# Channel-outermost q and k with one transfer per slot, and a new order at the head and the end of the scan

## The chip, the cores and the metric

The kernel runs on the eight cores of one Trainium2 chip. Each core handles two of the 16 images, and no core waits for another. The metric is the device time of the slowest core in microseconds (us), as the median of several runs. The engines of a core are named here as in the profile: PE is TensorE, DVE VectorE, ACT ScalarE, POOL GpSimd, SP SyncE, which here only issues transfers (its queue is SPq).

## The reference

Two layers follow one another, each with a residual. The first is a convolution with three selective scans (over the image, its left-right and its up-down mirror), the second is a neighbourhood attention with three branches of two heads of 16 channels, whose windows are 3, 5 and 7 wide at dilations 1, 2 and 3.

```
x = x + L0(gn(x)); x = x + L1(gn(x))          # gn: group norm, 32 groups
# L0, for each of x, x[..., ::-1], x[..., ::-1, :]:
h  = conv3x3(xi) + conv1_b ; xn = ln(h as 1024 tokens of 32 channels)
xz = xn @ in_proj.T ; xm, z = split(xz)
xc = silu(convd_b + sum over k of shifted xm * convd_w[:, k])       # 4 taps
dt, Bm, Cm = split(xc @ x_proj.T) ; dt = softplus(dt @ dt_proj.T + b)
h_t = exp(dt_t * A) * h_(t-1) + dt_t * x_t * B_t ; y_t = h_t . C_t   # 64 x 16 states
y  = (y + xc * D) * silu(z) ; out = y @ out_proj.T + skip * xn
# then the three are joined to 96 channels, ln, proj
# L1: qkv = x @ qkv_w.T + qkv_b, 96 channels per q, k, v = 3 branches x 2 heads x 16
attn = softmax(q * 0.25 . k[neighbours] + rpb) ; y = attn . v[neighbours]
out  = concat(y of the branches) @ proj.T + proj_b
```

## The kernel before

**Stages.** From 0 to about 57 us a core loads weights, normalises the images and convolves image 0. Then come 48 scan tiles, T = 0 to 47: six units U (two images times three mirrors), each of eight tiles of 8 channels times 16 states on 128 partitions and 1024 tokens. They end at about 275 us. From there to 298 us stand the last sums, image 0's q and k and image 1's layer norm; image 0's 25 attention pairs run from 298 to 342 us, image 1's from 346 to 390 us. A pair is a block of queries with its block of keys, for both heads.

**One list per engine.** `schedule()` (L143) writes out the order of the work by hand: `put` appends items to every engine's list, `at(slot, ...)` hangs items behind a scan tile or an attention pair, on the PE in that slot and on the others one slot later (or in the same one with `lag=0`). Each engine then walks through its list in order; an item that waits holds up all behind it on its engine. Semaphores join the engines.

**A scan tile.** PE spreads the unit's dt over the 128 rows (`decay`, L1034 to L1053) and its dt times x (`input`, L1015 to L1033). ACT takes exp of the first (`tile`), DVE multiplies the second by B (`tile`, L1534 to L1551) and runs the scan (`scan`, L1558), POOL multiplies by C (`scan`, L1681 to L1702) and PE sums over states (`sum`, L1054 to L1071). From tile 3 (DIRECT) on, the spread reads `stack`, in which dt and dt x stand as three bf16 parts (hi, mid, lo), 96 rows deep. A unit's parts are made by ACT (`hi`, `mid`), POOL or DVE (`rest` at L772, `lo` at L778), and SP moves them with four transfers of 192 KB (`stack`, L851 to L860). Tiles 0 to 2 read the raw values (L902).

**Work beside the scan.** Image 1's convolution (`conv`, L940 to L959; products at L955; its mean, variance and `xhat`, L1486 to L1493) is spread over slots 0 to 10; its mirrors (`flip`) follow. `xn4` (L828 to L840) loads four shifted copies of a mirror's tokens (512 KB), which `in_x` (L993 to L999) multiplies. One unit's `in_x`, `in_z` and the loads for the next are thus due in set slots. ACT's `silu` needs another table than `ln` and `exp`, so two table loads stand around it.

**q and k.** ACT and POOL order the normalised image into `xg`: raster for branch 0, four parity classes for branch 1 (`order` 0 and 1, L1325 to L1336), nine classes for branch 2 (`order` 2). `qk` (L1101 to L1108) forms half an image of q or k by three products of 32 columns, which PE runs side by side in column groups. ACT adds the bias and scales (L1339), and splits into hi and mid (`ahi` L1344, `amid` L1350); `arest` (L759) and `alo` (L763) stand on POOL for q and on DVE for k. Channels are in order branch, 16 channels, head after a reordering on POOL (L1655 to L1658), so each of 12 slots of `qk_st` (16 partitions) takes three transfers of 64 KB (`qk_load`, L875 to L888). The scores of pair 0 of an image wait for all of them:

```
QK_LOADS = 2 * SLOTS * NBR                                          # L54
pe.wait_ge(qk_loaded, 16 * QK_LOADS * (I + 1))                      # score, pair 0
for br in range(NBR):                                               # qk_load
    sp.dma_start(qk_st[I][slot * HD:(slot + 1) * HD, f, br * HEADS:(br + 1) * HEADS, :],
                 parts[rows_of(br), f, m, :]).then_inc(qk_loaded, 16)
```

Image 0's first products stand in the last unit's slots 5 to 7, its k's second half beside the last sums; image 1's stand behind pairs 6, 8, 10 and 12 of image 0, with q first. While the loads run, PE works on image 1's layer norm (`center` L1082, `var2` L1086, `proj` L1090, on ACT at L1314 and L1319) and on the first `values` (L1109 to L1116), which read image 0's `xg`.

Of the kernel before, what the change touches and what calls it, by code (L numbers as in the profile page):

```python
# [53 lines left out]
QK_LOADS = 2 * SLOTS * NBR  # L54
# [88 lines left out]
def schedule():  # L143
# [109 lines left out]
    for T in range(NTILES):  # L253
# [167 lines left out]
def program(nc, io, out_dram, planes, parts_dram, bc_dram):  # L421
    ctx = ExitStack()
    with ctx:
# [14 lines left out]
        qk_w = w["qk"].rearrange("p (f c) -> p f c", f=2)  # L438
# [33 lines left out]
        qk = early[:, NBR * L:(NBR + 2) * L].rearrange("p (f l) -> p f l", f=2)  # L472

# [166 lines left out]
        qk_turned = raw_tile(C, 2, C)  # L640
        qkv_b = raw_tile(C, 2)
# [13 lines left out]


# [124 lines left out]
        def _(sp):  # L781
# [9 lines left out]
            for b in range(NBR):  # L791
                sp.dma_start(qkv_b[rows_of(b)], io["weights"][WEIGHT_AT["qkv_b"]][rows_of(b), 0:2].rearrange("(h d) f -> d h f", h=HEADS)).then_inc(rest_loaded, 16)
# [1038 lines left out]
```

## Time and profile before

| | |
|---|---|
| median of three runs | 391.79 us (391.55 to 392.58) |
| the profiled execution | 392.33 us, with a span of 390.5 us on its slowest core |
| spans of the eight cores | 382.3 to 390.5 us |
| mean granted clock of PE on that core | 0.847 |
| busy over the span | PE 74%, DVE 72%, ACT 54%, POOL 50% |

A row of a timeline gives the start, the duration, the engine, the line in the kernel, the operation, the tile written and read, the count of joined instructions and, in brackets, the idle time before it and what ended it. A row of a stretch gives for each engine its busy time and count, then PE's granted clock as a share of full speed, the share of the 16 DMA engines and what they moved. The three operations on 128 by 1024 values, L1551, L1558 and L1702, are the tile's two on DVE and its one on POOL.

### The profile page before, as it was taken

The page shows a single profiled execution, that of the slowest core. Times are in us where ns is not written, and L with a number is a line of the kernel's source. Part 1 is how long each engine was busy: PE and PEld are TensorE (multiplying, and loading weights), DVE is VectorE, ACT ScalarE, POOL GpSimd, SP SyncE. Part 2 cuts the span into 40 slices and gives each one's busy share as a digit, 9 for nine tenths or more (in the row PEclk, how much of TensorE's full clock was granted, in tenths as well). Part 3 has the DMA queues.
Part 4 walks back from the last instruction along what each step waited for, and adds up shares of the span by engine and source line. Part 5 has one row for each costly group of instructions (what it writes and reads, how often), then busy time and mean ns, then how long its engine had stood idle before and what let it go on. Part 6 is the DMA issues. An engine that isn't in the chain of part 4 may idle for free.

```text
span 390.5 us, 4852 instructions; the slowest of 8 cores (382.3 to 390.5 us)
## 1 busy us (share of the span) xinstructions
PE 288.5 (74%) x1508; PEld 115.0 (29%) x1508; DVE 280.4 (72%) x525; ACT 212.5 (54%) x450; POOL 195.5 (50%) x177
## 2 busy tenths in 40 slices
PE   1899998697654685767884875589864698957884
PEld 1433232231100110110110121112344367845662
DVE  4324168477999259999999998998632457837884
ACT  1114565337856455485565463265532868847691
POOL 2200014274669236885775676685711746524460
PEclk9999999779985577896799899557995589968999
DMA  7569650662008403430250062000341004310101
GB/s 193 127 60 84 78 99 0 159 145 81 0 16 161 132 2 51 112 94 0 68 136 0 14 132 57 0 1 0 90 106 48 2 13 100 96 39 3 42 3 40
DMA packets 17163, 25.22 MB, mean 65 GB/s; under 512 B 3918, under 2 KB 11296, under 8 KB 17138
## 3 DMA queue, kind: packets, MB, share of 16 engines
q1 hardware_dynamic: 16994, 24.52, 29.5%
q10 hardware_dynamic: 144, 0.39, 0.4%
q8 instruction: 12, 0.20, 0.2%
q14 instruction: 13, 0.11, 0.1%
HBM read 11.92 MB, written 3.57 MB: 40 GB/s over the span
## 4 chain that ended last, share of the span: by engine, by line
PE 31%; DVE 22%; issue 14%; SPq 12%; DMA 10%; ACT 6%; POOL 2%; ACTq 0%; DVEq 0%; POOLq 0%
SPq L887 11%; DVE hs L1558 9%; PE psum L955 8%; DVE hs L1551 5%; DMA xn<-xseq 3%; PE psum L1052 2%; DMA stack<-part 2%; PE psum L1173 2%; PE psum L1150 2%; PE psum L978 2%; PE psum L1069 2%; PE psum L1032 2%; ACT arena L1186 2%; DVE stack L1602 2%; PE psum L998 1%
## 5 line engine op out<-in xcount | busy, mean ns | idle before, releaser
L1702 POOL TENSOR_TENSOR hs<-hs,arena 128x1024 f32<-128x1024 f32 x47 | 111.4, 2370 | 73.2 <-DVE hs L1558 30.3
L1558 DVE TENSOR_TENSOR_SCAN hs<-psum,hs 128x1024 f32<-128x1024 f32 x48 | 109.2, 2278 | 0.0
L1186 ACT ACTIVATE psum<-psum,a_col 128x1024 f32<-128x1024 f32 x48 | 52.0, 1084 | 77.0 <-PE psum L1052 72.5
L1551 DVE TENSOR_TENSOR hs<-psum,arena 128x1024 f32<-128x1024 f32 x48 | 58.2, 1212 | 28.1 <-PE psum L1032 21.9
L1729 POOL TENSOR_TENSOR stack<-stack,rden 128x384 f32<-128x384 f32 (+4 forms) x50 | 34.9, 699 | 47.7 <-DVE rden L1609 47.7
L1052 PE MATMUL psum<-stack,pick_dt 96*128 96x512 bf16 x90 | 33.4, 460 | 25.3 <-DVE hs L1558 25.3
L1186 ACT ACTIVATE stack<-stack,mx 128x192 f32<-128x192 f32 (+4 forms) x100 | 41.3, 417 | 19.0 <-DVE mx L1602 19.0
L1032 PE MATMUL psum<-stack,pick_dt 96*128 96x512 bf16 x90 | 34.3, 470 | 15.7 <-DVE hs L1551 10.8
L955 PE MATMUL psum<-early 96*96 96x512 f32 x72 | 38.5, 676 | 1.9 <-DVE early L1473 1.9
L1602 DVE CUSTOM_DVE_ANT_0 stack<-psum,bias 128x192 f32<-128x192 f32 (+4 forms) x100 | 27.1, 308 | 16.8 <-PE psum L1132 16.2
L1069 PE MATMUL psum<-hs,consts 128*32 128x512 f32 x192 | 34.0, 770 | 2.1 <-ACT early L1186 1.0
L1150 PE MATMUL psum<-consts,stack 128*96 128x128 f32 (+4 forms) x164 | 29.5, 301 | 2.2 <-POOL stack L1729 0.7
L717 DVE COPY xz<-psum 96x512 f32<-96x512 f32 (+1 forms) x32 | 21.8, 681 | 6.1 <-PE psum L1150 5.8
L1052 PEld LDWEIGHTS psum<-stack,pick_dt 96*128 96x128 bf16 x90 | 6.3, 103 | 61.0 <-DVE hs L1558 44.5
L1032 PEld LDWEIGHTS psum<-stack,pick_dt 96*128 96x128 bf16 x90 | 6.5, 105 | 55.2 <-DVE hs L1551 30.2
L772 POOL TENSOR_TENSOR hs<-hs,part 128x512 f32<-128x512 f32 x1 | 1.2, 1156 | 42.1 <-ACT part L1186 42.1
L1150 PEld LDWEIGHTS psum<-consts,stack 128*96 128x96 f32 (+4 forms) x164 | 19.7, 145 | 4.2 <-POOL stack L1729 2.4
L955 PEld LDWEIGHTS psum<-early 96*96 96x96 f32 x72 | 12.6, 186 | 23.5 <-issue 21.2
L1186 ACT ACTIVATION_READ_ACCUMULATOR stack<-stack,mx 128x1 f32 (+3 forms) x100 | 19.1, 191 | 0.0
L1186 ACT ACTIVATE part<-arena 128x512 bf16<-128x512 f32 x20 | 12.1, 624 | 11.1 <-DVE arena L1529 5.5
L1116 PEld LDWEIGHTS psum<-wts,early 96*80 96x80 f32 (+4 forms) x164 | 16.7, 178 | 3.3 <-ACT arena L1186 1.4
L1116 PE MATMUL psum<-wts,early 96*80 96x32 f32 (+4 forms) x164 | 17.0, 257 | 0.9 <-ACT arena L1186 0.9
(174 smaller groups left out, 472.1 us busy)
## 6 DMA issues: line engine op xcount, KB each, us to landing
arena<-bc_scratch SPq DMA_DIRECT2D x10, 512.0 KB
stack<-part SPq DMA_DIRECT2D x24, 192.0 KB, 3.3
qk_st<-parts SPq DMA_DIRECT2D x36, 64.0 KB, 2.2
hs<-parts SPq DMA_DIRECT2D x36, 64.0 KB, 2.2
xn<-xseq SPq DMA_DIRECT2D x4, 512.0 KB, 7.3
xin<-in_x SPq DMA_DIRECT2D x2, 384.0 KB, 6.9
out<-xin SPq DMA_DIRECT2D x4, 192.0 KB, 2.1
plane_scratch<-plane_scratch SPq DMA_DIRECT2D x2, 332.8 KB
```

What stands on the lines that cost most here:

```text
L887: sp.dma_start(qk_st[I][slot * HD:(slot + 1) * HD, f, br * HEADS:(br + 1) * HEADS, :], parts[rows_of(br), f, m, :]).then_inc(qk_loaded, 16)
L955: i = nc.tensor.matmul(conv_ps[I][h][0:C, :], conv_w[:, tap, :], xpad[:, I, y0 + h * H // 2:y0 + (h + 1) * H // 2, x0:x0 + W], start=tap = ...
L1032: i = nc.tensor.matmul(dx_ps[:, columns(h)], pick_dt[:, t // 2, :], stack[:, v, 1, 2 * h + t % 2, :], start=True, stop=True)
L1052: i = nc.tensor.matmul(dt_ps[T % 2][:, columns(h)], pick_dt[:, t // 2, :], stack[:, U % 2, 0, 2 * h + t % 2, :], start=True, stop=True)
L1069: i = nc.tensor.matmul(y_ps[o:o + CB, :], sum_states[:, m, :], hs[:, (U * TILES + 2 * m + g) % RING, columns(h)], start=m == 0, stop=m == ...
L1150: m = nc.tensor.transpose(pt_ps[0:nk, bank(I, p), o:o + nq], sc[0:nq, ring(I, p), h, at:at + nk], ident[0:nq, 0:nq])
L1186: return nc.scalar.activation(out, in_, func, **k)
L1551: tt(hs[:, T % RING, :], dx_ps, bc[:, v, 0, :], ALU.mult).then_inc(u_done, 1)
L1558: nc.vector.tensor_tensor_scan(state, dt_ps[T % 2], state, 0.0, ALU.mult, ALU.add).then_inc(scan_done, 1)
L1602: nc.vector.tensor_tensor_reduce(sc[0:nq, r, h, 0:nk], s_ps[0:nq, bank(I, p), h * SEG:h * SEG + nk], bias(br, i, h), -1.0, 3e38, ALU.add, ...
L1702: tt(state, state, bc[:, v, 1, :], ALU.mult).then_inc(hc_done, 1)
L1729: tt(e, e, rden[0:nq, r, :].rearrange("p (h o) -> p h o", o=1).to_broadcast([nq, HEADS, nk]), ALU.mult).then_inc(norm_done, 1)
```

## The change

**q and k.** Their channels are put in order 16 channels, branch, head, so that one slot is 16 partitions of 12 KB in one transfer of 192 KB, and an image has 12 loads instead of 36. A tile `turn`, the identity with its columns reordered (three POOL copies), replaces the seven copies on POOL, and the bias is turned by one small product, so that three small loads go. A new item `turn_qk` on POOL at slot 35 writes the turned k weights and three q weights that are zero outside their branch's columns (three memsets, six copies). Half of k is then one 96-wide product on the raster `xg`, which waits for branch 0's order alone; half of q is three accumulating 96-wide products, one per branch. k now stands in raster order in every branch, and the scores read it with steps of 2 or 3 tokens in branches 1 and 2 (`positions`).

**Head.** `mid` and `lo` of unit 0 stand ahead of image 0's `bc 0 3` on ACT and ahead of scan 0's product on POOL, and `stack 0` follows at once. DVE runs scan 2 ahead of tile 3. The second half of image 1's convolution takes three taps in each of slots 1 to 3 (before: 2, 2, 2 and 3 in slots 1 to 4); `var 1 0` moves from slot 1 to 2, `xhat 1 0` from 3 to 4, `var 1 1` from 8 to 5, `xhat 1 1` from 10 to 7. The flips of image 1 move from slots 11 to 13 to 8 to 10, `xn4 3` from 11 to 8, `xn4 4` from 11 to 12. `in_x 2` with its ACT work moves one slot ahead, with silu for units 0 and 1. The residuals move back to slots 16 and 18.

**End of the scan.** k's two halves move to the last unit's slots 4 and 5, its hi part to slot 6 and its first load to slot 7. q's halves stand on PE before and after the last sum, and q's parts behind them. For image 1, k comes first, behind pairs 6 and 8, and q behind pairs 10 and 12.

```diff
-QK_LOADS = 2 * SLOTS * NBR
+QK_LOADS = 2 * SLOTS
...
+    if what == "k" and br:
+        v = x.rearrange("p (h w) -> p h w", h=H)
+        if br == 1:
+            c, t = divmod(i, 2)
+            first = c // 2 + 2 * 6 * t
+            return v[:, first:first + 2 * KROWS1 - 1:2, c % 2::2]
+        a, b = CLASS2[i][:2]
+        return v[:, a::3, b::3]
...
-    at(0, ("bc", 0, 3), ("mid", 0, 0), ("mid", 0, 1), ("sp_exp", 1), ("sp_log", 1), ("lo", 0, 1), ("stack", 0), lag=0)
+    at(0, ("stack", 0), ("bc", 0, 3), ("sp_exp", 1), ("sp_log", 1), lag=0)
...
+            x_at = first + 5 - (n == 2)
...
-            at(first + 6, ("silu_table",), *(("silu_z", U) for U in ((0,), (1, 2), (3, 4), (5,))[n - 2]), lag=0)
-            at(first + 5, ("in_x", n))
-            at(first + 6, ("ln_table",), lag=0)
+            at(x_at + 1, ("silu_table",), *(("silu_z", U) for U in ((0, 1), (2,), (3, 4), (5,))[n - 2]), lag=0)
+            at(x_at, ("in_x", n))
+            at(x_at + 1, ("ln_table",), lag=0)
...
-            at(max(first - 6, 11), ("xn4", n), lag=0)
+            at((8, 12, 18)[n - 3], ("xn4", n), lag=0)
...
-    at(1, ("var", 1, 0))
-    at(3, ("xhat", 1, 0), lag=0)
+    at(2, ("var", 1, 0))
+    at(4, ("xhat", 1, 0), lag=0)
     for n in range(3):
-        at(1 + n, conv(1, 1, 2 * n, 2 * n + 2))
-    at(4, conv(1, 1, 6, 9))
+        at(1 + n, conv(1, 1, 3 * n, 3 * n + 3))
...
-    at(8, ("var", 1, 1))
-    at(10, ("xhat", 1, 1), lag=0)
+    at(5, ("var", 1, 1))
+    at(7, ("xhat", 1, 1), lag=0)
-    at(8, ("residual", 0), lag=0)
-    at(12, ("residual", 1), lag=0)
+    at(16, ("residual", 0), lag=0)
+    at(18, ("residual", 1), lag=0)
...
-        at(11 + br, ("flip", 1, br, None), lag=0)
+        at(8 + br, ("flip", 1, br, None), lag=0)
+    at(35, ("turn_qk",), lag=0)
...
-    at(slot(5, 5), ("qk", 0, 0, 0))
-    at(slot(5, 6), ("qk", 0, 0, 1))
-    at(slot(5, 7), ("ahi", 0, 0), lag=0)
-    at(slot(5, 7), ("qk", 0, 1, 0))
+    for n in range(2):
+        at(slot(5, 4 + n), ("qk", 0, 1, n))
+    at(slot(5, 6), ("ahi", 0, 1), lag=0)
+    at(slot(5, 7), ("qk_load", 0, 1, 0), lag=0)
...
+        if T == DIRECT:
+            put(("scan", *divmod(T - 1, TILES)))
         put(("tile", U, t))
         if T == 0:
-            put(("rest", 0, 1), ("scan", 0, 0))
-        elif T > 1:
+            put(("rest", 0, 1), ("mid", 0, 0), ("mid", 0, 1), ("lo", 0, 1), ("scan", 0, 0))
+        elif T > 1 and T != DIRECT:
             put(("scan", *divmod(T - 1, TILES)))
...
-    put(("sum", last, TAPS - 2), ("qk", 0, 1, 1), ("sum", last, TAPS - 1), ("gate", last), ("qk_load", 0, 0, 0),
-        ("ahi", 0, 1), ("arest", 0, 0), ("arest", 0, 1), ("amid", 0, 0), ("qk_load", 0, 1, 0), ("amid", 0, 1),
-        ("out", 1, 0), ("out", 1, 1), ("alo", 0, 0), ("alo", 0, 1), ("zero", 1), *(("qk_load", 0, f, m) for m in (1, 2) for f in range(2)))
+    put(("sum", last, TAPS - 2), ("arest", 0, 1), ("qk", 0, 0, 0), ("sum", last, TAPS - 1), ("qk", 0, 0, 1),
+        ("ahi", 0, 0), ("arest", 0, 0), ("amid", 0, 1), ("qk_load", 0, 0, 0), ("amid", 0, 0), ("gate", last),
+        ("out", 1, 0), ("out", 1, 1), ("alo", 0, 1), ("alo", 0, 0), ("zero", 1), *(("qk_load", 0, f, m) for m in (1, 2) for f in (1, 0)))
...
-        at(pair(0, 6 + 2 * n), ("qk", 1, *divmod(n, 2)))
-    for f, first in enumerate((9, 13)):
+        at(pair(0, 6 + 2 * n), ("qk", 1, 1 - n // 2, n % 2))
+    for f, first in ((1, 9), (0, 13)):
...
-    for n, f, m in ((12, 0, 0), (13, 0, 1), (15, 1, 0), (15, 0, 2), (17, 1, 1), (17, 1, 2)):
+    for n, f, m in ((11, 1, 0), (13, 1, 1), (14, 1, 2), (15, 0, 0), (17, 0, 1), (17, 0, 2)):
...
+                    if U >= 4:
                         read_of(sp, ("in_z", U - 2))
+                        read_of(sp, ("in_x", U - 2))
...
-                        for br in range(NBR):
-                            sp.dma_start(qk_st[I][slot * HD:(slot + 1) * HD, f, br * HEADS:(br + 1) * HEADS, :],
-                                         parts[rows_of(br), f, m, :]).then_inc(qk_loaded, 16)
+                        sp.dma_start(qk_st[I][slot * HD:(slot + 1) * HD, f, :, :], parts[:, f, m, :]).then_inc(qk_loaded, 16)
...
-                    pe.wait_ge(xg_done, 2 * (I + 1))
-                    pe.wait_ge(select_done, 3)
-                    pe.wait_ge(xg_done2, len(CLASS2) * (I + 1))
-                    for br in range(NBR):
-                        i = nc.tensor.matmul(front[rows_of(br), :], qk_w[:, f, rows_of(br)], xg[:, br, columns(h)], start=True, stop=True)
+                    pe.wait_ge(turn_done, 2)
+                    pe.wait_ge(xg_done, 2 * I + 1 + (f == 0))
+                    if f == 0:
+                        pe.wait_ge(xg_done2, len(CLASS2) * (I + 1))
+                    if f:
+                        i = nc.tensor.matmul(front[0:C, :], k_turned, xg[:, 0, columns(h)], start=True, stop=True)
+                    else:
+                        for br in range(NBR):
+                            i = nc.tensor.matmul(front[0:C, :], q_turned[br], xg[:, br, columns(h)], start=br == 0, stop=br == NBR - 1)
...
+                elif name == "turn_qk":
+                    read_of(pool, ("in_z", UNITS - 1))
+                    for b in range(NBR):
+                        m = nc.gpsimd.memset(q_turned[b], 0.0)
+                    m.then_inc(turn_done, 1)
+                    pool.wait_ge(turn_done, 1)
+                    for b in range(NBR):
+                        nc.gpsimd.tensor_copy(turned(k_turned)[:, :, b, :], qk_w[:, 1, b, :, :])
+                        m = nc.gpsimd.tensor_copy(turned(q_turned[b])[:, :, b, :], qk_w[:, 0, b, :, :])
+                    m.then_inc(turn_done, 1)
```

## Rows read from the trace of the kernel before

**Rows 1.** The page's part 4: the chain that ended last, by line.

```profile
SPq L887 11%; DVE hs L1558 9%; PE psum L955 8%; DVE hs L1551 5%; DMA xn<-xseq 3%; PE psum L1052 2%; DMA stack<-part 2%; PE psum L1173 2%; PE psum L1150 2%; PE psum L978 2%; PE psum L1069 2%; PE psum L1032 2%; ACT arena L1186 2%; DVE stack L1602 2%; PE psum L998 1%
```

**Rows 2.** Stretches: busy us by engine; last granted clock, DMA share, GB/s.

```profile
57.00:99.00 42.00, 34.45 (x98) 10.43 (x97) 29.90 (x23) 21.23 (x29) 19.45 (x11) 0.88 0.37 90
...
122.00:144.00 22.00, 14.74 (x38) 3.26 (x34) 10.94 (x8) 10.80 (x12) 10.67 (x9) 0.55 0.38 94
...
144.00:232.00 88.00, 62.12 (x233) 12.42 (x234) 87.58 (x68) 51.69 (x68) 61.58 (x36) 0.86 0.26 62
```

**Rows 3.** Timeline of VectorE: tiles 3, 6 and 8.

```profile
75.02 1.22 DVE L1551 TENSOR_TENSOR hs<-psum,arena 128x1024 f32<-128x1024 f32 x1 [5.63 <-PE psum L1032]
...
92.35 1.23 DVE L1551 TENSOR_TENSOR hs<-psum,arena 128x1024 f32<-128x1024 f32 x1 [2.60 <-PE psum L1069]
...
99.00 1.20 DVE L1551 TENSOR_TENSOR hs<-psum,arena 128x1024 f32<-128x1024 f32 x1
```

**Rows 4.** Timelines of all engines and of the queue around stack 0.

```profile
58.13 0.68 DVE L772 TENSOR_TENSOR hs<-hs,part 128x512 f32<-128x512 f32 x1
...
61.21 1.14 ACT L1186 ACTIVATE part<-hs 128x512 bf16<-128x512 f32 x2
...
67.62 1.15 POOL L778 TENSOR_TENSOR part<-hs,part 128x512 bf16<-128x512 f32 x1
...
68.80 2.67 SPq L860 DMA_DIRECT2D stack<-part  x4
...
66.93 1.07 PE L966 MATMUL psum<-sq,consts 96*96 96x512 f32 x2 [1.59 <-ACT early L1186]
...
69.65 1.13 PE L902 MATMUL psum<-hs,qk_st 64*128 64x512 f32 x4
...
73.97 1.01 PE L1032 MATMUL psum<-stack,pick_dt 96*128 96x512 bf16 x2 [3.19 <-DMA stack<-part]
```

**Rows 5.** Timelines of SyncE's queue, TensorE, VectorE around in_x 3.

```profile
116.35 7.08 SPq L840 DMA_DIRECT2D xn<-xseq  x2
...
129.00 1.98 PE L998 MATMUL psum<-xn,in_xw 128*64 128x512 f32 x4 [5.50 <-DMA xn<-xseq]
...
134.54 1.23 DVE L1551 TENSOR_TENSOR hs<-psum,arena 128x1024 f32<-128x1024 f32 x1 [7.00 <-PE psum L1032]
```

**Rows 6.** Timeline of TensorE: 96-wide conv products, and a packed k product.

```profile
74.77 3.62 PE L955 MATMUL psum<-early 96*96 96x512 f32 x4
...
85.55 2.74 PE L955 MATMUL psum<-early 96*96 96x512 f32 x6
...
268.31 1.06 PE L1107 MATMUL psum<-early,wts 96*32 96x512 f32 x6
```

**Rows 7.** Timelines of four engines, last scan's product to first score.

```profile
274.06 1.33 DVE L1562 TENSOR_TENSOR hs<-hs,arena 128x1024 f32<-128x1024 f32 x1
...
281.87 1.08 ACT L1186 ACTIVATE sq<-psum 96x512 f32<-96x512 f32 x2 [2.30 <-DVE parts L763]
...
278.54 2.14 POOL L763 TENSOR_TENSOR parts<-rest,parts 96x1024 bf16<-96x1024 f32 x1 [1.17 <-ACT parts L1186]
...
298.09 0.77 PE L1132 MATMUL psum<-qk_st 96*128 96x192 bf16 x4 [8.22 <-DMA qk_st<-parts]
```

**Rows 8.** Image 0's q and k loads: SyncE's queue, and a tenth microsecond.

```profile
272.75 23.65 SPq L887 DMA_DIRECT2D qk_st<-parts  x36
...
284.50:284.60 0.10, 0.10 (x5) 0.10 (x3) 0.00 (x0) 0.10 (x1) 0.00 (x0) 1.00 1.18 266
```

**Rows 9.** Timeline of TensorE at image 1's first q product and first score.

```profile
310.34 1.93 PE L1107 MATMUL psum<-early,wts 96*32 96x512 f32 x6 [3.14 <-POOL early L747]
...
345.87 0.50 PE L1132 MATMUL psum<-hs 96*128 96x192 bf16 x2 [4.49 <-DMA hs<-parts]
```

**Rows 10.** Costliest groups of ScalarE by shape: copies into xg, 298 to 390.

```profile
L1186 ACT ACTIVATE early<-xin,small 96x256 f32<-96x256 f32 x4 | 2.1, 614 | 0.0
...
L1186 ACT ACTIVATE early<-xin,small 96x1024 f32<-96x1024 f32 x1 | 1.2, 1241 | 0.0
```

More of the change, by code:

```diff
@@ L437, in program @@
         out_w = w["out"].rearrange("p (h c) -> p h c", h=2)
-        qk_w = w["qk"].rearrange("p (f c) -> p f c", f=2)
+        qk_w = w["qk"].rearrange("p (f b h d) -> p f b d h", f=2, b=NBR, h=HEADS)
+        q_last = sb("q_turned", [C, C])
         v_w = w["v"].rearrange("p (b c) -> p b c", b=NBR)
@@ L472, in program @@
         qk = early[:, NBR * L:(NBR + 2) * L].rearrange("p (f l) -> p f l", f=2)
+        k_turned = early[:, (NBR + 2) * L:(NBR + 2) * L + C]
+        at_in = WEIGHT_AT["in_x"][1].start
+        q_turned = [wts[0:C, at_in + n * C:at_in + (n + 1) * C] for n in range(2)] + [q_last[:, :]]
         xn4 = sb("xn4", [128, 2, L])
@@ L538, in program @@
         select_done = sem("select_done")
+        turn_done = sem("turn_done")
         conv_b_done = sem("conv_b_done")
@@ L639, in program @@
         select = raw_tile(128, DIRECT, 128)
-        qk_turned = raw_tile(C, 2, C)
-        qkv_b = raw_tile(C, 2)
+        turn = raw_tile(C, C)
         bc_w0 = raw_tile(128, 2 * 128).rearrange("p (n o s) -> p n o s", n=2, o=D8)
@@ L654, in need, with turned @@
                 eng.wait_ge(s, value)
+        def turned(x):
+            return x.rearrange("p (d b h) -> p d b h", b=NBR, h=HEADS)
+        ident_by = ident[0:C, 0:C].rearrange("p (b h d) -> p b d h", b=NBR, h=HEADS)
         def sm(I, n, k=1):
@@ L790, in _ @@
                     sp.dma_start(dst[rows_of(U)], io["weights"][WEIGHT_AT[name]].rearrange("(c t) o -> c t o", t=TAPS)).then_inc(rest_loaded, 16)
-            for b in range(NBR):
-                sp.dma_start(qkv_b[rows_of(b)], io["weights"][WEIGHT_AT["qkv_b"]][rows_of(b), 0:2].rearrange("(h d) f -> d h f", h=HEADS)).then_inc(rest_loaded, 16)
             for U in range(2):
@@ L923, in _ @@
                 elif name == "join_weights":
-                    pe.wait_ge(rest_loaded, 16 * 11)
+                    pe.wait_ge(rest_loaded, 16 * 8)
                     for h in range(2):
@@ L929, in _ @@
                     nc.tensor.matmul(y_ps[0:C, 129:130], w["o"], w["qkv_b"][:, 2:3], start=True, stop=True)
+                    pe.wait_ge(select_done, 2)
+                    nc.tensor.matmul(y_ps[0:C, 130:132], turn, w["qkv_b"][:, 0:2], start=True, stop=True)
                     pe.wait_ge(proj_scaled, 1)
@@ L1433, in join_weights @@
             def join_weights():
-                dve.wait_ge(rest_loaded, 16 * 11)
+                dve.wait_ge(rest_loaded, 16 * 8)
                 nc.vector.tensor_copy(pick_dt[:, :, :].rearrange("p k c -> p (k c)"), rest[:, 0:TAPS * 128])
@@ L1438, in join_weights @@
                 tt(in_x0, in_x0, taps0, ALU.mult)
-                nc.vector.tensor_scalar(q_b[:, 0:1], qkv_b[:, 0:1], HD ** -0.5, None, ALU.mult)
-                nc.vector.tensor_copy(q_b[:, 1:2], qkv_b[:, 1:2])
                 nc.vector.tensor_scalar(d_diag[:, :], ident, w["d_par"], None, ALU.mult)
@@ L1443, in join_weights @@
                 nc.vector.tensor_copy(dt_w[:, :], y_ps[:, 0:128])
+                nc.vector.tensor_scalar(q_b[:, 0:1], y_ps[0:C, 130:131], HD ** -0.5, None, ALU.mult)
+                nc.vector.tensor_copy(q_b[:, 1:2], y_ps[0:C, 131:132])
                 tt(proj_b[:, :], y_ps[0:C, 128:129], w["proj_b"], ALU.add)
@@ L1651, in _ @@
                     pool.wait_ge(select_done, 1)
-                    for f in range(2):
-                        for b in range(NBR):
-                            src = qk_w[:, f, rows_of(b)].rearrange("p (h d) -> p d h", h=HEADS)
-                            m = nc.gpsimd.tensor_copy(qk_turned[:, f, rows_of(b)].rearrange("p (d h) -> p d h", h=HEADS), src)
+                    for b in range(NBR):
+                        m = nc.gpsimd.tensor_copy(turned(turn)[:, :, b, :], ident_by[:, b, :, :])
                     m.then_inc(select_done, 1)
-                    pool.wait_ge(select_done, 2)
-                    nc.gpsimd.tensor_copy(qk_w, qk_turned).then_inc(select_done, 1)
+                elif name == "turn_qk":
[4 more added lines that the diff above has]
+                    pool.wait_ge(turn_done, 1)
+                    for b in range(NBR):
+                        nc.gpsimd.tensor_copy(turned(k_turned)[:, :, b, :], qk_w[:, 1, b, :, :])
+                        m = nc.gpsimd.tensor_copy(turned(q_turned[b])[:, :, b, :], qk_w[:, 0, b, :, :])
+                    m.then_inc(turn_done, 1)
                 elif name == "rest" and by_pool(item):
```

## The prediction, made before the changed kernel ran

> **What bounds the kernel now.** I read the chain of waits first: its largest line is not arithmetic but SyncE's queue issuing the q and k loads, 11% of the span, and behind it stand the two scan lines of DVE, the transfers of `xn4` and `stack`, and many small shares of PE [rows 1]. So I went through the span by stretch. From 144 to 232 us DVE is busy for 87.6 of 88 us: nothing but less DVE work can shorten that, and the change takes none away. The 42 us before 99 us hold 29.9 us of DVE work, and the 22 us from 122 to 144 us only 10.9, at a granted clock of 0.55, nearly all at 1.2 GHz [rows 2]. The change therefore pays, or not, in the gaps: the head, the stretch around 129 us, the end of the scan, and the start of image 1's pairs. All four are waits whose releaser the trace names: DVE waits 5.63 us for tile 3 and 2.60 for tile 6 [rows 3], PE 3.19 for the first stack [rows 4] and 5.50 for `xn4 3` [rows 5], 8.22 for image 0's loads [rows 7] and 4.49 for image 1's [rows 9].
>
> **Head.** `stack 0` is issued at 68.80, when POOL has finished `lo 0 1` at 67.62 plus 1.15; PE gets it 5.17 us later, at 73.97. The last input of that chain is `rest 0 1`, done on DVE at 58.13 + 0.68 = 58.8. In the new order one `mid` (0.57, half of the row of two) and one `lo` (1.15) follow directly, so the issue moves to 58.8 + 0.57 + 1.15, with a little for the handovers 60.7, and the landing to 65.8 [rows 4]. That is 8 us earlier, but not 8 us of gain, since PE is late next. In front of the decay of tile 2 (69.65) it lacks the variance product with its wait (1.07 + 1.59) and has one more conv product (0.91, a third of a row at 2.4 GHz [rows 6]): 69.65 − 2.66 + 0.91 = 67.9. It takes 1.13, ACT's exp 1.1, and scan 2, which now stands ahead of tile 3, about 2.2 (an undisturbed tile with its scan takes (99.00 − 92.35)/2 = 3.33, of which the multiplication is 1.2 [rows 3]). So tile 3 starts at 72.4 instead of 75.02. From there DVE needs five tiles of 3.33 and some 2.5 for four smaller operations (`rest`, `lo` and two `xhat`, 0.6 each), which puts tile 8 at 91.5; for PE, which must fit six conv products into slots 2 and 3, I add 0.8. Tile 8 then starts at 92.3 instead of 99.00, and one of the `xhat` (0.6) no longer stands behind it: **−7.3**. The ends: 0 if PE falls to the lower clock (a conv product is then 1.81, half of the row of two [rows 6]; six are 5.4 us dearer, and the sum and `in_x 2` with them), and −8.2 if DVE never waits.
>
> **xn4.** Today `xn4 3` is issued at 116.35 behind the flips, and PE waits 5.50 for it, until 129.00; that wait is most of the 7.00 for which DVE waits at tile 15 [rows 5]. With the flips and the load three slots (some 10 us) earlier it lands before `in_x 3` is due, as long as `xhat 1 1`, moved up with them, is on time. SP's queue is walked in order, so `bc_store 2` and `bc_load 2` now stand behind the wait for the flip; they are due two units later. **−5.5**, ends 0 and −7.0 (the whole of DVE's wait). Behind tile 16 DVE has no gaps to give back [rows 2]; `turn_qk` costs nothing there: POOL has 26 of the 88 us free, and its nine small operations are each below the 1.15 of a 128 by 512 one [rows 4]. If a scan product were due just then, it costs up to 1 us. The bias's extra product and the three loads less, both at the start, I put at nothing: that stage waits for convolution, ends ±0.3.
>
> **End of the scan.** The two k products in slots 4 and 5 stand in front of the last tiles: a 96-wide product is 0.91, at the lower clock 1.81 [rows 6], of which I let 1.0 reach the end (0 to 2). The last scan's product, done at 274.06 + 1.33 = 275.4 [rows 7], moves to 276.4. Then the last sum, 1.0, and the second half of q, three times 0.91: 280.1. ACT's bias and hi, at 0.57 per 512 columns [rows 4], end at 281.8; `arest` on POOL (2.14 [rows 7]) at 284.0; `amid` at 285.1. `center`, queued behind it on ACT, goes from 281.87 to 285.1: **+3.2**, and with it all of image 1's layer norm. Today PE is through with that at 298.09 − 8.22 = 289.9 and waits for loads [rows 7]; now it is through at 293.1. What must land by then: k's hi goes out before 277, and from 281.8 nine transfers of 192 KB follow. Today's 36 take 23.65 us, 0.657 each [rows 8], and between them the 16 engines are idle: while one flows it moves 266 GB/s in a tenth of a microsecond [rows 8]. At that pace 192 KB are 0.75 us; nine are 7 us, and the last parts (`alo`, 2.14 behind `amid`) set the end, near 290. So PE, not the loads, ends last: the first score moves from 298.09 to 293.1, **−5.0**. Ends: +1.4 (below) and −7.
>
> **Image 0's pairs.** The k product no longer waits 3.14 for POOL's class order [rows 9]: −3.1. The packed half of q, 1.06, becomes 2.7 [rows 6], twice 1.7 more, of which 2.1 on the path, as PE is the busier engine there. The scores' strided k: the nearest row is ACT's, where four strided copies of 256 columns take 2.46 and one contiguous of 1024 takes 1.24 [rows 10]; but these are four instructions against one, so most of it is starting cost. If the factor of 2 held on PE, 34 strided products of 0.25 [rows 9] would gain 8.5 us per image; I take 1.0, the end nearer to nothing, because the conv products too read windows of a padded image, and 0.91 is no slower than the 1.06 of the packed, contiguous product [rows 6]. Together **0.0**, ends −3 and +12.
>
> **Image 1's start.** Its loads now begin at pair 11, with k, and the last six at pairs 15 to 17, some 14 us before PE is ready; at 0.75 each they land in time, and the 4.49 [rows 9] goes: **−4.5**. What is late next is the first softmax on an empty pipeline, which is there today.
>
> **The sum.** −7.3 − 5.5 − 5.0 + 0.0 − 4.5 = −22.3. Against the profiled execution (392.33, span 390.5, so 1.8 around it) that is 370.0; this execution stands 0.5 over the median of 391.79, so 369.5 for the median.
>
> **Rivals.** (1) The transfers into 16 partitions don't get faster: 192 KB take three times 0.657 = 1.97 us. Nine from 281.8 end at 299.5, and the first score moves by +1.4 instead of −5.0; image 1's twelve, from 317.4 (298.1 + 11 pairs of 1.76), end at 341, just in time. The time is 369.5 + 6.4 = 376. For it speaks that the destination is one narrow strip; against it that today's 64 KB into the same strip reach 266 GB/s [rows 8]. The Trainium skill, "SBUF — State Buffer", section "Door 1: The DMA port swizzle", says that a DMA's bandwidth depends on how many of the 16 ports its partitions reach; by its map 16 adjacent partitions reach four, an estimate of 109 GB/s from its 435, or 1.8 us for 192 KB, and the sum by it would be 375. The tenth of a microsecond speaks against this rule here, if its bytes were landing and not only read.
>
> (2) PE in the head is granted the lower clock or is short of room, and the head and `xn4` give half: 369.5 + 6.4 = 376. For it: the row of four conv records at 74.77 is at half speed [rows 6], and the moved steps have to fit. Against it: it is slow just after the wait of 3.19 [rows 4], which goes.
>
> (3) The strided scores or q products weigh on the pairs: a quarter of the 17 us plus q's full 3.4 instead of 2.1, some +5.5: 375.
>
> (4) Slower: a transfer of 192 KB takes over 2.74 us. With t for one, image 0's score moves by 281.8 + 9t − 298.1, image 1's by 317.4 + 12t − 345.9, and 21t = 44.8 + 12.8 gives break-even at 2.74 us; at 3.0 the time is 391.8 − 12.8 + 10.7 + 7.5 = 397. The issue of four `stack` transfers of the same size and their landing take 5.17 [rows 4], 1.3 each, against it.
>
> **How the numbers follow.** Forecast 0.50; (1) 0.22, (2) 0.18, (3) 0.06, (4) 0.04. The likeliest is 369.5. The lower end, 361, takes the better ends of the head, `xn4`, score and pairs; the upper, 381, holds (1) to (3) singly and nearly (1) and (2) together, 382. A measurement of this kernel can tell about 0.3% (1.2 us) from no change. Faster by more: the first four but for the corner where (1), (2) and (3) meet, 0.94; within it 0.02; slower 0.04.
>
> **What would show it.** Right: tile 3 near 72 and tile 8 near 92 us; no DMA wait at `in_x 3`; twelve issues instead of thirty-six at the q and k loads; PE starting image 0's first score from its own queue near 280 (293.1 − 12.8); no wait at image 1's first score; scores' mean near 0.25. Wrong: landing of a 192 KB load over 2 us behind its predecessor (1); conv products at 1.8 after tile 3 (2); scores or q products at double length (3).

## The result, and the profile after

The changed kernel took **375.99 us** (375.00 to 376.82, four runs) against 392.19 for the kernel before in the same comparison; the ratio is 0.9581, with a 95% interval of 0.9542 to 0.9619. The forecast was 369.5 in a range of 361 to 381. So the direction and the range held, but 6.5 us of the expected 22.3 are missing, and the sum hides misses in both directions. Some executions run in a slower state of the chip, whatever the kernel: the ratios and their intervals leave them out, the medians hold them (one run each of the experiments on `xn4 3` and on both edits).

To see where, I cut both profiled executions at five places of the timelines (the multiplication of tiles 0, 8, 16 and 47 on DVE, and PE's first score of each image) and took the mean over the eight cores, since the slowest core is number 6 before and number 5 after, and the start differs by up to 2.5 us from core to core.

| us, mean of eight cores | before | after | change | forecast |
|---|---|---|---|---|
| start to tile 0 | 57.2 | 57.5 | +0.3 | 0 |
| tile 0 to tile 8 | 41.4 | 40.0 | **−1.4** | −6.7 |
| tile 8 to tile 16 | 41.8 | 33.3 | **−8.5** | −6.1 (0.6 of the head, 5.5) |
| tile 16 to tile 47 | 125.0 | 124.5 | −0.5 | +1.0 (k's products) |
| tile 47 to image 0's first score | 29.4 | 29.5 | **+0.1** | −6.0 (of them 1.0 for k's shift) |
| first score to image 1's first score | 47.4 | 41.9 | −5.5 | −4.5 |
| the rest | 44.8 | 43.8 | −1.0 | 0 |

The page's part 4 of the changed kernel, the chain that ended last, by engine and by line, answers to [rows 1]:

```profile
PE 42%; DVE 25%; issue 18%; DMA 7%; ACT 4%; POOL 3%; ACTq 0%; DVEq 0%; SPq 0%; POOLq 0%
DVE hs L1586 10%; PE psum L979 10%; DVE hs L1579 5%; PE psum L1178 3%; DMA qk_st<-parts 3%; PE psum L1201 3%; PE psum L1144 3%; PE psum L1135 2%; DMA stack<-part 2%; PE psum L1093 2%; PE psum L1076 2%; PE psum L1160 2%; PE psum L1002 2%; DMA xin<-in_x 2%; PE psum L1056 2%
```

The queue's 11% are gone from the list, as the engines' line says too (SPq 0%). But what took their place is not PE alone: `DMA qk_st<-parts` stands there with 3%, which is some 11 us. The loads are still waited for, now as transfers and not as issues.

**The head.** The timeline of DVE, core 5, tiles 3, 5, 6, 7 and 8, answers to [rows 3]; tile 0 is 1.97 us later on this core than on the one shown before.

```profile
74.49 1.20 DVE L1579 TENSOR_TENSOR hs<-psum,arena 128x1024 f32<-128x1024 f32 x1
...
82.02 1.23 DVE L1579 TENSOR_TENSOR hs<-psum,arena 128x1024 f32<-128x1024 f32 x1 [1.53 <-PE psum L1056]
...
87.46 1.23 DVE L1579 TENSOR_TENSOR hs<-psum,arena 128x1024 f32<-128x1024 f32 x1 [1.44 <-PE psum L1093]
...
94.66 1.22 DVE L1579 TENSOR_TENSOR hs<-psum,arena 128x1024 f32<-128x1024 f32 x1 [3.78 <-PE psum L1056]
...
98.58 1.21 DVE L1579 TENSOR_TENSOR hs<-psum,arena 128x1024 f32<-128x1024 f32 x1
```

The wait of 5.63 for tile 3 is gone: it starts right behind scan 2, at 74.49 − 1.97 = 72.5, where 72.4 was expected. Then waits return, and the largest is new: 3.78 us for tile 7, whose input PE makes late. PE's timeline says what it was doing:

```profile
71.05 0.61 PE L1056 MATMUL psum<-stack,pick_dt 96*128 96x512 bf16 x2
...
84.28 1.08 PE L1022 MATMUL psum<-xn,in_xw 128*64 128x512 f32 x4 [2.30 <-ACT xz L1214]
...
90.11 2.00 PE L990 MATMUL psum<-sq,consts 96*96 96x512 f32 x2 [2.79 <-ACT xz L1214]
...
94.03 0.60 PE L1056 MATMUL psum<-stack,pick_dt 96*128 96x512 bf16 x2
```

The input of tile 3 (71.05) no longer waits for a transfer, against the 3.19 of [rows 4]. The input of tile 7 is the one at 94.03, and PE's list has it behind `var 1 1` (L990), which waited 2.79 for ACT. ACT's timeline shows why:

```profile
85.93 1.09 ACT L1214 ACTIVATE psum<-psum,a_col 128x1024 f32<-128x1024 f32 x1 [0.56 <-PE psum L1076]
87.04 1.28 ACT L1232 ACT_TABLE_LOAD   x1
88.33 1.15 ACT L1214 ACTIVATE xz<-xz 128x512 f32<-128x512 f32 x2
89.39 0.67 ACT L1214 ACTIVATE xz<-psum,wts 128x512 f32<-128x512 f32 x1
```

ACT did the exp of tile 5, then the table load of 1.28, silu for two units (1.15), and only then the copy of `in_x 2` that frees the accumulator which `var 1 1` writes. In the kernel before `var 1 1` stood three slots behind `in_x 2`; the change put it straight behind.

**xn4.** SyncE's queue, and then PE at the first product of `in_x 3`, answer to [rows 5]:

```profile
103.91 0.60 SPq L864 DMA_DIRECT2D xn<-xseq  x1
```

```profile
122.42 1.98 PE L1022 MATMUL psum<-xn,in_xw 128*64 128x512 f32 x4
```

The load goes out 12 us earlier and PE finds it there: no wait in brackets. It lands 6.0 us after its issue. In the kernel before, the same load stood right behind two of 512 KB (`bc_load`, issued from 115.02) and took 12.5 us, from 116.35 to 128.86; at 6.0 it would have landed at 122.4, ahead of PE, which came for it at 123.5 (an estimate; the loads beside it were not tried apart from the late issue). In the changed kernel it is `xn4 4`, issued at 116.35, that takes 14.3 us, and nothing is due on it yet.

**The end of the scan.** PE's timeline from k's second half (L1132) and the second half of q (L1135) to the first score, against [rows 6, 7]:

```profile
253.99 1.10 PE L1132 MATMUL psum<-early 96*96 96x512 f32 x2 [0.68 <-ACT early L1214]
...
266.11 1.96 PE L1135 MATMUL psum<-early,wts 96*96 96x512 f32 x4
267.90 1.02 PE L1135 MATMUL psum<-early,q_turned 96*96 96x512 f32 x2
...
279.73 2.41 PE L1144 MATMUL psum<-wts,early 96*80 96x32 f32 x32
287.57 0.77 PE L1160 MATMUL psum<-qk_st 96*128 96x192 bf16 x4 [5.43 <-DMA qk_st<-parts]
```

Half of k takes 1.10, half of q 1.96 and 1.02 joined rows, some 2.8. PE is through with image 1's norm and the first `values` at 279.73 + 2.41 = 282.1, which is 24.1 behind the start of tile 47 (258.08); before it was 21.4. That is +2.6 counted from tile 47, where the forecast had +2.2 (its 3.2 less the 1.0 by which tile 47 was to be later). And then it waits 5.43 for loads. The loads' line, with the durations of the issues in ns and the times from issue to landing, and the stretches in which they flow (last the share of the 16 DMA engines, and GB/s), against [rows 8]:

```profile
L910 SPq DMA_DIRECT2D qk_st<-parts x12: 577/588/623, 258.4 to 276.3; - x12
...
DMA to landing us min/median/max: 4.0/6.2/11.3
```

```profile
272.00:274.00 2.00, 2.00 (x11) 0.94 (x10) 2.00 (x2) 1.02 (x1) 0.95 (x1) 1.00 1.03 182
274.00:278.00 4.00, 4.00 (x33) 2.91 (x31) 0.03 (x1) 3.06 (x7) 3.33 (x4) 1.00 1.08 122
278.00:282.00 4.00, 4.00 (x38) 2.92 (x37) 2.62 (x4) 1.05 (x2) 1.26 (x1) 1.00 1.07 125
282.00:286.00 4.00, 0.14 (x2) 0.03 (x1) 1.24 (x3) 0.59 (x1) 0.00 (x0) 0.84 0.91 103
```

An issue costs 0.59 us, so all are out by 276.9, about when the forecast had the last one landed (near 290, less the 12.8 us saved before); but a landing takes up to 11.3 us. From 272 on the 16 engines are busy for the whole time, and after a start at 182 they move 122 to 125 GB/s: nine loads of 196.6 kB in 13.7 us, or 1.5 us each, twice the 0.75 of the forecast.

**The pairs.** Scores by shape (count, then busy us and mean ns): image 0's of branch 0 (192 columns), image 1's of branch 1 (160 columns, in steps of 2 tokens now) and of branch 2 (110 columns, in steps of 3). Then image 1's two in the kernel before, and PE at image 1's first score, which answers to [rows 9]:

```profile
L1160 PE MATMUL psum<-qk_st 96*128 96x192 bf16 x16 | 3.2, 287 | 6.3 <-DMA qk_st<-parts 5.4 <-DVE mx L1630 0.8
...
L1160 PE MATMUL psum<-hs 96*128 96x160 bf16 x16 | 2.7, 253 | 0.0
...
L1160 PE MATMUL psum<-hs 96*110 96x110 bf16 x8 | 1.4, 261 | 1.0 <-DVE mx L1630 0.8
```

```profile
L1132 PE MATMUL psum<-hs 96*128 96x160 bf16 x16 | 2.6, 248 | 0.0
...
L1132 PE MATMUL psum<-hs 96*110 96x110 bf16 x8 | 1.2, 234 | 1.1 <-DVE mx L1602 0.9
```

```profile
328.61 0.34 PE L1160 MATMUL psum<-hs 96*128 96x192 bf16 x2
```

Branch 0's k was contiguous before and is so now; only the other two branches can show what the steps cost. Steps of 2 cost next to nothing (253 for 248 ns), steps of 3 some tenth (261 for 234). Over all eight cores the 34 strided scores of an image take 0.1 us more in image 0 and 0.4 in image 1, less than the 1.0 of the forecast. Image 1's first score has no wait ahead of it.

### The profile page after: what moved, and what is told of

Read it like the earlier page. It is cut to its first block, busy times and chain, and to the rows that moved or that the text cites. A ratio compares the mean times of both kernels' runs of the same rounds, so it can differ in the third digit from the quotient of the medians.

```text
span 373.8 us, 4774 instructions; the slowest of 8 cores (366.8 to 373.8 us)
## 1 busy us (share of the span) xinstructions
PE 288.0 (77%) x1494; PEld 117.9 (32%) x1494; DVE 281.8 (75%) x525; ACT 212.5 (57%) x450; POOL 195.4 (52%) x182
## 4 chain that ended last, share of the span: by engine, by line
PE 42%; DVE 25%; issue 18%; DMA 7%; ACT 4%; POOL 3%; ACTq 0%; DVEq 0%; SPq 0%; POOLq 0%
DVE hs L1586 10%; PE psum L979 10%; DVE hs L1579 5%; PE psum L1178 3%; DMA qk_st<-parts 3%; PE psum L1201 3%; PE psum L1144 3%; PE psum L1135 2%; DMA stack<-part 2%; PE psum L1093 2%; PE psum L1076 2%; PE psum L1160 2%; PE psum L1002 2%; DMA xin<-in_x 2%; PE psum L1056 2%
## 5 line engine op out<-in xcount | busy, mean ns | idle before, releaser
L1076 PE MATMUL psum<-stack,pick_dt 96*128 96x512 bf16 x90 | 32.1, 444 | 24.6 <-DVE hs L1586 24.6
L1056 PE MATMUL psum<-stack,pick_dt 96*128 96x512 bf16 x90 | 31.6, 438 | 14.3 <-DVE hs L1579 13.3
L979 PE MATMUL psum<-early 96*96 96x512 f32 x72 | 36.7, 653 | 1.9 <-DVE early L1501 1.9
L1093 PE MATMUL psum<-hs,consts 128*32 128x512 f32 x192 | 33.2, 771 | 1.7 <-POOL hs L1735 0.8
L1178 PE MATMUL psum<-consts,stack 128*96 128x128 f32 (+4 forms) x164 | 27.8, 287 | 1.7 <-POOL stack L1762 0.7
L1178 PEld LDWEIGHTS psum<-consts,stack 128*96 128x96 f32 (+4 forms) x164 | 18.9, 139 | 3.8 <-issue 1.9
L979 PEld LDWEIGHTS psum<-early 96*96 96x96 f32 x72 | 11.8, 175 | 22.4 <-issue 20.4
```

The costliest lines, as they stand in the source:

```text
L979: i = nc.tensor.matmul(conv_ps[I][h][0:C, :], conv_w[:, tap, :], xpad[:, I, y0 + h * H // 2:y0 + (h + 1) * H // 2, x0:x0 + W], start=tap = ...
L1056: i = nc.tensor.matmul(dx_ps[:, columns(h)], pick_dt[:, t // 2, :], stack[:, v, 1, 2 * h + t % 2, :], start=True, stop=True)
L1076: i = nc.tensor.matmul(dt_ps[T % 2][:, columns(h)], pick_dt[:, t // 2, :], stack[:, U % 2, 0, 2 * h + t % 2, :], start=True, stop=True)
L1093: i = nc.tensor.matmul(y_ps[o:o + CB, :], sum_states[:, m, :], hs[:, (U * TILES + 2 * m + g) % RING, columns(h)], start=m == 0, stop=m == ...
L1178: m = nc.tensor.transpose(pt_ps[0:nk, bank(I, p), o:o + nq], sc[0:nq, ring(I, p), h, at:at + nk], ident[0:nq, 0:nq])
```

## The experiments

The edits are made in the changed kernel unless another is named. The theory at this point: two losses stand apart from each other, the narrow destination of the loads behind the scan, and `var 1 1`'s place in the head.

**Spread channels.** A slot's 16 channels go to every sixth partition.

```diff
-sp.dma_start(qk_st[I][slot * HD:(slot + 1) * HD, f, :, :], parts[:, f, m, :])
+sp.dma_start(qk_st[I][slot::SLOTS, f, :, :], parts[:, f, m, :])
```

> The changed kernel, but a slot's 16 channels go to every sixth of the 96 partitions instead of 16 neighbours (the same for q and k, so the scores are the same sums); bytes, rows of 2 KB, number and order of the transfers stay. Theory (the narrow destination strip limits): the nine loads behind q's hi part, 13.7 us at some 125 GB/s in the changed kernel, take 7 to 9 us at over 200 GB/s, image 0's first score no longer waits for a DMA (5.4 us there), the way from tile 47 to the first score falls from 29.5 to 24 to 25 us, and the time from 376.0 to 370 to 372. Rival (the source, the rows of 2 KB or the 16 engines limit, whatever the destination): still 120 to 130 GB/s, the wait of 5.4 stays, 375 to 377.

Measured: 369.99 us (369.09 to 371.22), ratio to the kernel before 0.9432 (0.9390 to 0.9475). From tile 47 to the first score it is 23.9 on each of the eight cores. The stretches of its loads (core 7), and PE's last `values` and first score:

```profile
273.00:275.00 2.00, 2.00 (x9) 0.85 (x10) 2.00 (x2) 0.84 (x1) 1.13 (x1) 1.00 0.82 248
275.00:279.00 4.00, 4.00 (x33) 2.92 (x31) 0.21 (x1) 3.10 (x6) 3.33 (x4) 1.00 1.00 257
279.00:281.00 2.00, 2.00 (x10) 0.92 (x10) 0.68 (x1) 1.20 (x3) 0.00 (x0) 1.00 0.57 128
```

```profile
280.90 2.41 PE L1144 MATMUL psum<-wts,early 96*80 96x32 f32 x32
283.15 0.47 PE L1160 MATMUL psum<-qk_st 96*128 96x192 bf16 x4
```

The same bytes in the same rows move at about 257 GB/s instead of 125, and PE goes from the `values` to the score without a wait. The source side and the row size are thereby out as the limit at 125: only the destination was changed. Of the two expectations the theory's held.

**Every second partition.** A middle dose of the same:

```diff
+sp.dma_start(qk_st[I][slot // 2 * 32 + slot % 2:slot // 2 * 32 + 32:2, f, :, :], parts[:, f, m, :])
```

> As the run before, but a slot's 16 channels go to every second partition of a block of 32, so its reach is between the strip of 16 and the 96. Theory (the reach of the destination limits, in proportion): 170 to 250 GB/s, the nine loads in 7 to 10 us, and as PE is ready 5.4 us earlier than the loads of the changed kernel, most of that wait goes: 370.5 to 372.5. Rival (source or engines): 120 to 130 GB/s and 375 to 377.

Measured: 369.66 us (368.36 to 370.60), 0.9419 (0.9379 to 0.9460), which is no different from the run before, and again 23.9 on all cores. The stretches (core 7):

```profile
271.00:273.00 2.00, 2.00 (x8) 0.85 (x9) 2.00 (x2) 0.76 (x1) 1.21 (x1) 1.00 0.81 237
273.00:277.00 4.00, 4.00 (x33) 2.91 (x31) 0.29 (x1) 3.09 (x6) 3.33 (x4) 1.00 1.07 249
277.00:279.00 2.00, 2.00 (x10) 0.92 (x10) 0.60 (x1) 1.29 (x3) 0.00 (x0) 1.00 0.72 152
```

Spreading over a block of 32 partitions already gives 249 GB/s, and over 96 it is hardly more. So the theory "in proportion" holds for the first doubling only; from there something else limits at about 250; what it is was not tried.

**Three transfers per slot**, on spread channels:

```diff
-QK_LOADS = 2 * SLOTS
+QK_LOADS = 2 * SLOTS * NBR
-sp.dma_start(qk_st[I][slot::SLOTS, f, :, :], parts[:, f, m, :]).then_inc(qk_loaded, 16)
+for a, b in ((0, 6), (6, 11), (11, 16)):
+    sp.dma_start(qk_st[I][slot + SLOTS * a:SLOTS * b:SLOTS, f, :, :],
+                 parts[6 * a:6 * b, f, m, :]).then_inc(qk_loaded, 16)
```

> The changed kernel with spread channels, but three transfers per slot (of 72, 60 and 60 KB) instead of one, so 36 loads per image as in the kernel before. Theory (what one transfer per slot removes is SyncE's issue time, some 0.6 us each): the 27 loads behind q's hi part take 16 to 18 us however fast each one moves, image 0's first score waits 6 to 9 us for them, and from tile 47 to the first score it is 30 to 33 us instead of 23.9: 375 to 379. Rival (the spread alone brings the gain, the number of transfers does nothing): 369 to 372.

Measured: 390.02 us (386.55 to 391.53), 0.9929 (0.9896 to 0.9962). The loads' lines, and PE at image 0's first score:

```profile
L911 SPq DMA_DIRECT2D qk_st<-parts x36: 716/733/828, 257.9 to 289.8; - x36
L911 SPq DMA_DIRECT2D hs<-parts x36: 731/732/739, 311.9 to 339.1; - x36
```

```profile
292.42 0.77 PE L1162 MATMUL psum<-qk_st 96*128 96x192 bf16 x4 [11.46 <-DMA qk_st<-parts]
```

The number of issues matters, and more than expected: one costs 0.73 us here instead of 0.59, so that 27 take 20 us; 35.5 us pass from tile 47 to the first score, where 30 to 33 were expected, and image 1's first score waits 6.6 us as well, which was not expected at all. The last issue ends at 290.5 and the score starts at 292.42, so it is the issues that it waits for. The theory's mechanism holds, its size was too small. One transfer per slot is thus worth 20 us on these channels against these three pieces. It is not the partition step that makes an issue dearer: whole slots with the same step take 0.586 in the run with spread channels.

**var 1 1 a slot later.**

```diff
-    at(5, ("var", 1, 1))
-    at(7, ("xhat", 1, 1), lag=0)
+    at(6, ("var", 1, 1))
+    at(8, ("xhat", 1, 1), lag=0)
```

> The changed kernel with var 1 1 one slot later (6 instead of 5) and xhat 1 1 in slot 8 instead of 7. Theory: in the changed kernel DVE waits 3.8 us for tile 7, because PE's queue holds the input of tile 7 behind var 1 1, which waits for ACT's copy of in_x 2 behind a table load and two silu; one slot later this wait falls below 1.5, tile 8 comes 2 to 4 us earlier, and the time falls to 372 to 374. Rival (the granted clock or ACT's own queue, with exp of tile 6 behind the tables, sets tile 7): less than 1 us at tile 8, 375 to 377.

Measured: 371.33 us (370.23 to 374.46), 0.9477 (0.9423 to 0.9532). From tile 0 to tile 8 it is 35.9 instead of 40.0 (mean of eight cores), a little more than the 2 to 4 us expected. DVE's timeline of tiles 6, 7 and 8, and `var 1 1` on PE:

```profile
87.08 1.23 DVE L1579 TENSOR_TENSOR hs<-psum,arena 128x1024 f32<-128x1024 f32 x1 [1.44 <-PE psum L1093]
...
90.42 1.20 DVE L1579 TENSOR_TENSOR hs<-psum,arena 128x1024 f32<-128x1024 f32 x1
...
94.32 1.20 DVE L1579 TENSOR_TENSOR hs<-psum,arena 128x1024 f32<-128x1024 f32 x1
```

```profile
89.73 1.10 PE L990 MATMUL psum<-sq,consts 96*96 96x512 f32 x2 [0.76 <-ACT xz L1214]
```

The wait of 3.78 for tile 7 is gone altogether, and DVE goes from tile 6 to 8 in 3.3 and 3.9. The two table loads still stand ahead of tile 6's exp, so they had not set it. The clock had a share, behind the wait: in the changed kernel `var 1 1` takes 2.00 after its 2.79 of waiting and 1.10 here, and with the two products that follow it some 1.8 of the 3.78 us are work at the lower clock (granted 0.66 from 89.5 to 94.5 there, 1.00 from 89 to 94 here).

**xn4 3 and the flips moved back.**

```diff
-            at((8, 12, 18)[n - 3], ("xn4", n), lag=0)
+            at((11, 12, 18)[n - 3], ("xn4", n), lag=0)
-        at(8 + br, ("flip", 1, br, None), lag=0)
+        at(11 + br, ("flip", 1, br, None), lag=0)
```

> The changed kernel with image 1's flips back in slots 11 to 13 and xn4 3 back in slot 11. Theory: the DMA wait at in_x 3 returns, 4 to 7 us, and with it the stretch from tile 8 to 16 goes from 33.3 back towards 41.8: 381 to 385. Rival (that stretch became shorter by the other moves, the clock and the rest of the order): under 2 us, 375 to 378.

Measured: 383.44 us (381.21 to 385.09), 0.9738 (0.9678 to 0.9798). From tile 8 to 16 it takes 40.9 instead of 33.3. PE at the two products of `in_x 3`:

```profile
129.54 1.98 PE L1022 MATMUL psum<-xn,in_xw 128*64 128x512 f32 x4 [6.98 <-DMA xn<-xseq]
...
136.18 1.60 PE L1022 MATMUL psum<-xn,wts 128*64 128x512 f32 x4 [1.99 <-ACT xz L1214]
```

The wait is back, at 6.98 on this core and 6.6 in the mean of the eight. The two moves are worth 7.6 us in this stretch and 6.2 in the time, by the ratios; the wait is most of that. The second product's wait for ACT is no part of it, since the changed kernel has it too (2.40). The granted clock is lower than there (0.67 from 122 to 144 us on this core, 0.80 from 112 to 134 in the changed kernel); what share of the remaining 1.0 it has was not tried.

**Both edits.** Spread channels and `var 1 1` a slot later.

> The changed kernel with both edits at once: channels spread over every sixth partition, and var 1 1 in slot 6 with xhat 1 1 in slot 8. Theory (two separate losses, in the head and behind the scan, with DVE bound in between): the gains add, -4 and -5.5 against the changed kernel, 365 to 368. Rival (the earlier head only moves a wait, or the loads meet other transfers): no better than the better of the two, 369 to 371.

Measured: 368.92 us (366.86 to 369.46, six runs), 0.9398 (0.9353 to 0.9443), which is 0.9398/0.9581 = 0.981 of the changed kernel. DVE's tiles 6 to 8:

```profile
87.59 1.23 DVE L1579 TENSOR_TENSOR hs<-psum,arena 128x1024 f32<-128x1024 f32 x1 [2.67 <-PE psum L1093]
...
90.92 1.20 DVE L1579 TENSOR_TENSOR hs<-psum,arena 128x1024 f32<-128x1024 f32 x1
...
94.24 1.20 DVE L1579 TENSOR_TENSOR hs<-psum,arena 128x1024 f32<-128x1024 f32 x1
```

Tile 0 to 8 takes 36.0 and tile 47 to the first score 23.9, as with each edit alone, so the two gains stand side by side in their stages. The mean of the cores' spans shows it too: 370.6 us in the changed kernel, 364.8 with the spread alone, 367.2 with `var 1 1` alone, 362.2 with both. The slowest core's time does not: it falls by 7.1, less than the 9.5 expected, and ends between the theory's 365 to 368 and the rival's 369 to 371, with an interval that overlaps those of both spread versions. Cores differ in when they start (56.7 to 59.2 us to tile 0), between tiles 16 and 47 (124.2 to 126.3) and in image 1's stage (43.5 to 45.3), and the time is that of the core for which these fall together.

**The first stack as before**, put into the version with both edits.

```diff
-    at(0, ("stack", 0), ("bc", 0, 3), ("sp_exp", 1), ("sp_log", 1), lag=0)
+    at(0, ("bc", 0, 3), ("mid", 0, 0), ("mid", 0, 1), ("sp_exp", 1), ("sp_log", 1), ("lo", 0, 1), ("stack", 0), lag=0)
...
-            put(("rest", 0, 1), ("mid", 0, 0), ("mid", 0, 1), ("lo", 0, 1), ("scan", 0, 0))
+            put(("rest", 0, 1), ("scan", 0, 0))
```

> The run before, with the order of stack 0 as in the kernel before: bc 0 3 ahead of both mid on ACT, scan 0's product ahead of lo 0 1 on POOL. Theory (the first stack sets tile 3): it is issued some 5 to 8 us later, the wait of PE for it returns, tile 3 starts 2 to 5 us later, and as DVE is nearly bound from there on, tile 8 and the end move by 2 to 5 us: 368 to 372. Rival (conv products and the rest of PE's queue set tile 8 whatever the stack does): under 1 us, 365 to 368.

Measured: 371.96 us (371.52 to 374.25, six runs), 0.9493 (0.9454 to 0.9533). PE's first input from the stack and the conv products of two slots, and DVE's tiles 3 and 4:

```profile
75.25 1.01 PE L1056 MATMUL psum<-stack,pick_dt 96*128 96x512 bf16 x2 [5.00 <-DMA stack<-part]
...
77.77 4.87 PE L979 MATMUL psum<-early 96*96 96x512 f32 x6
...
85.85 2.82 PE L979 MATMUL psum<-early 96*96 96x512 f32 x6
```

```profile
76.30 1.22 DVE L1579 TENSOR_TENSOR hs<-psum,arena 128x1024 f32<-128x1024 f32 x1 [2.59 <-PE psum L1056]
...
83.64 1.23 DVE L1579 TENSOR_TENSOR hs<-psum,arena 128x1024 f32<-128x1024 f32 x1 [5.51 <-PE psum L1056]
```

PE waits 5.00 for the stack, and behind that wait three conv products take 4.87 at the lower clock (granted 0.57 from 75 to 83 us) where three take 2.82 behind them (1.00 from 83 to 89). A late stack so costs twice: 2.6 at tile 3 and 5.5 at tile 4. The mean from tile 0 to tile 8 goes from 36.0 to 44.1, far more than the 2 to 5 us expected; 3.0 us of that show in the slowest core's time (3.7 by the ratios), while the mean of the cores' spans rises from 362.2 to 369.1.

## Why the prediction was partly right and partly wrong

**The bounds were right.** The gaps that moved are among the four named, and the stretch between tile 16 and tile 47 changed by 0.5 us only, k's products and `turn_qk` included; the price of 1.0 for k's products was not seen. Two ends were added up a little off, without effect here: −7.3 and 0.8 make −8.1, not −8.2, and the better ends give 362, not 361. That the time fell into the range, and on the 376 of rivals (1) and (2), is partly luck: the head and the end of the scan missed by 5.3 and 6.1 us, and `xn4`, tiles 16 to 47, the pairs and the rest gave 2.4, 1.5, 1.0 and 1.0 more than forecast.

**The head: the right stack, a wrong remainder.** Tile 3 came at 72.5 for a forecast of 72.4. The step that failed is the 0.8 added "for PE" up to tile 8: I counted PE's products, but not the order in its list. `var 1 1` moved behind `in_x 2`, and that behind a table load and two silu on ACT; the description of the change names those moves, and I did not ask who waits for whom. It measured 4.1 of the 5.3 us that the head lost (the run with `var 1 1` later); the other 1.2 stay open, with waits of 1.53 and 1.44 at tiles 5 and 6 that stand in that run too. Rival (2) has a size, 6.4, near those 5.3, but not the cause: its sign, conv products at 1.8 after tile 3, is not there. Three of them take 2.74 and 2.82 us at 72.35 and 78.30, 0.94 each at most, and they run at that pace on all eight cores. On this core the lower clock comes in only behind the wait of `var 1 1`. The head's mechanism itself is as stated: the run with the old stack order loses 8.1 us up to tile 8.

**xn4: right, too small.** −5.5 was forecast, and undoing it cost 7.6 in its stretch and 6.2 in the time, on either side of the end of −7.0.

**The end of the scan: rival (1).** The chain over q, ACT and POOL was right within 0.4 us (+2.6 for +2.2, counted from tile 47), and so was the weight of the issues, as the run with three transfers per slot shows. But the first score did not start from PE's own queue near 280; it started at 287.57, behind a DMA. The term that failed is "At that pace 192 KB are 0.75 us". The tenth of a microsecond with 266 GB/s [rows 8] was a burst of 64 KB with idle time behind it, not a rate that a strip of 16 partitions sustains. Sustained it is 1.5 us, between the 0.75 of the forecast and the 1.97 of the rival. Of the 8.22 us that PE waited before, 2.6 went to its own longer chain, and the new wait of 5.4 took the rest, which came back when the channels were spread (29.5 to 23.9 us).

The Trainium skill, "SBUF — State Buffer", section "Door 1: The DMA port swizzle", says that bandwidth follows the number of ports that the partitions reach. By that rule I had estimated 109 GB/s for the strip and let the burst speak against it. The runs agree with its direction, 125 GB/s for loads into one strip after another; its map gives eight ports for every second partition of 32, an estimate of 217, and 249 were measured; and for the 13 or 14 ports of every sixth partition the rate stops near 257. Worked out from its 1.8 us, my sum by the rule is 374.4, not 375. What the runs show is that the destination's reach sets the rate; that the ports are the reason was not tried apart from it.

**The pairs and image 1: right.** The wait went, 4.49 us on the slowest core before and 4.1 in the mean; the other 1.4 of the −5.5 came from the pairs before it, for which 0.0 was forecast. The strided k cost 0.1 and 0.4 us per image instead of 1.0. That rival (3) was far from this is shown by the strided scores, at 0.25 to 0.26 us instead of double their length.

## What to carry to other kernels

Read a transfer's pace from a stretch in which the DMA engines never pause, with the same destination; a burst between issues tells nothing of it. A transfer that becomes larger to save issues should, as here, also reach more partitions, and where the rows are only summed over, their order is free to be spread. And when a step is moved up, walk the list of every engine that it passes: what costs is not the moved work, but the buffer that its neighbour frees later.

## What had not been expected of the hardware

- Loads into strips of sixteen neighbouring partitions moved 122 to 125 GB/s with all 16 DMA engines busy; the same rows to every second or sixth partition 249 to 257 GB/s.
- An issue of a load on SyncE took 0.58 to 0.59 us for whole slots, with a partition step or without, and 0.73 for the three uneven pieces of a slot; what in their form makes it dearer was not tried.
- A wait of 5.0 us on PE was followed by three products at 4.87 us instead of 2.82, at a granted clock of 0.57, so that the delay at the next tile (5.5) was larger than at the tile that waited (2.6).
- A load of 512 KB took 6.0 us from issue to landing by itself and 12.5 to 14.3 us right behind two others of its size.
